# Moving steps within the group loop of a gated state-space block: kernels, coefficient spreads and mask

## The chip, the cores and the metric

The kernel runs on one core of a Trainium2 chip. The core has a matrix engine (PE, with PEld for its weight loads), a vector engine (DVE), a scalar engine (ACT), a general engine (POOL) and an engine that issues DMAs (SP); each works its own list of instructions in the order written, and they wait for one another by semaphores. The metric is the device time of one execution in microseconds, the median of the runs.

## The reference

The reference chains three residual blocks on x (16 batches of 64 tokens, width 512), each on a layer norm of x: cross-attention over 1601 context rows with one shared key and value head, a state-space block, and a mixture of low-rank maps routed to two of 32 prototypes. The change touches the state-space block alone:

```python
proj = einsum('btd,od->bto', x, W_in)            # gate, value_raw, params
value = silu(dw_bias + causal conv of value_raw, 4 taps)
dt = clip(softplus(params[..., 0] + dt_bias), DT_MIN, DT_MAX); kd = K_MAX * sigmoid(params[..., 1])
bc = einsum('bti,oi->bto', value, W_bc).reshape(B, T, 32, 4, 32)
bc = bc / (sqrt(sum(bc * bc, -1)) + EPS)         # Bz, Bx, Cz, Cx for 32 heads
def step(z, s):                                   # T = 64 steps, per head
    S = 1 / (1 + dt * kd + dt * dt * A)
    z = S * (z - dt * A * s + dt * Bz * u); s = s + dt * z + dt * Bx * u
    y = Cz . z + Cx . s
out = einsum((y + skip * value) * silu(gate), W_out)
```

## The kernel before

The state-space block is worked in two halves of 512 token columns (8 batches each, `hf`). In a half, `wide` makes the value products, then a loop runs over 8 groups (`g`) of four heads, and then come the gate and the output products. The per-step state is not carried with the values: DVE runs a recurrence of 2x2 matrices on the coefficients alone (`recur`, three small operations a step), and scales the rows of bc by its results (`vectors`), so that the output of a group is a masked 64x64 kernel for each batch and head (`kernels`) times the values (`outputs`).

**PE, the loop at lines 757 to 782.** For each group: four products `bc(g, 0..3)` of 24 matmuls each (8 blocks of the inner width, three fp16 splits), into PSUM banks 0 to 3; `outputs(g-2)` and `values(g)`, a transposition of the group's values into bank 6, both after the first product; `kernels(g-1)` after the fourth, into banks 6 and 7; then `ss(g)`, the sums of squares. `kernels` waits for `s_bt` and `s_ct` of its group, `outputs` for the mask (`s_kk`) and for `s_yv`, which DVE raises when it has read the previous outputs, `ss` for the fourth Square (`s_sq`). In some groups `later_spread` gives a unit u, and six `spread(u, m)` broadcast the coefficients of 32 steps of the recurrence into banks 6 and 7: two after the second product, four after the third. They wait for `s_utc` (bank 6 has been read) and for one another's eviction (`s_bcc`).

**ACT, the loop at lines 1022 to 1063.** First the copy of the transposed values out of bank 6 (`ut`, L1038, `s_utc`). Then for each of four products a Square into `rn` (L1043) and a copy into `raw` (L1049). A Square waits for `s_normed`, that is for DVE's multiplication by the previous group's rows, since `rn` holds them; the copies wait for `s_bt` or `s_craw` of the previous group. The spreads' evictions (L992) follow the copies of the second and the third product, and wait for the end of the unit of the recurrence whose coefficients they overwrite. Then `norm` (L1030 to L1034) makes the norm rows from the sums, and L1061 to L1063 invert the next determinant.

**SP.** For each weight chunk that has been used it loads the next two halves (L366, L367); after the second chunk of a group it stores the norm rows to DRAM and reads them back spread over partitions (L371, L374), which raises `s_rn`.

**DVE, the loop at lines 1420 to 1427.** `vectors(g)` multiplies the copied values by dt (L1402), waits for the landed rows, multiplies (L1404, `s_normed`), and makes `bt` (L1407 to L1409) and `ct` (L1411 to L1416). `chunk(g)` runs 16 steps of the recurrence of a later pass (L1302, L1304, L1307), in all groups of half 0 and the first four of half 1. Then `determinant(g+1)` (L1391 to L1393), `outputs(g-1)` (L1367, `s_yv`) and `masked(g)` (L1358, `s_kk`), which waits for `kernels(g)`.

Of the kernel before, what the change touches and what calls it, by code (L numbers as in the profile page):

```python
# [25 lines left out]
ACT = mybir.ActivationFunctionType  # L26
# [48 lines left out]
def build(nc, x_in, ctx_in, w_in, wkv_in, wp_in, proto_in, protot_in, bias_in, conv_in, dwb_in, skip_in, alog_in,  # L75
          dtb_in, temp_in, out):
    es = ExitStack()
    with es:
# [354 lines left out]
        def _(pe):  # L433
# [196 lines left out]
            def spread(u, m):  # L630

                wait(pe, s_bcc, 6 * u + m - 1)
                gp, j = divmod(m, 3)
                hf, p, th = u // SUB, u // 2 % NPASS, u % 2
                for k in range(2):
                    c0 = (PG * p + 2 * gp + k) * P
                    last = mm(ps[:, 6 + m % 2, HC * k:HC * (k + 1)], (sel_a, sel_1, sel_1)[j][0:96, c0:c0 + P],
                              pd[0:96, hf, j % 2, HC * th:HC * (th + 1)], start=True, stop=True)
                last.then_inc(s_bc, 1)
# [8 lines left out]
            for hf in range(2):  # L648
# [25 lines left out]
                def bc(g, j):  # L674

                    G = NG * hf + g
                    s = chunk_at(hf, 2 + 2 * g + j // 2)
                    if j % 2 == 0:
                        weights_there(pe, s)
                    wait(pe, s_raw, 4 * (G - 1) + j + 1)  # L680
                    if g == 0:
                        wait(pe, s_xo, 4 * hf)
                        pe.wait_ge(s_dtc, 1)
                    hi = wh[:, s % 2, :].rearrange("p (k j n) -> p k j n", k=VC, j=2)
                    lo = wl[:, s % 2, :].rearrange("p (k j n) -> p k j n", k=VC, j=2)
                    k = 0
                    for a, b in ((hi, vh), (hi, vl), (lo, vh)):
                        for c in range(VC):
                            last = mm(bank(j), a[:, c, j % 2, :], b[:, c, :], start=(k == 0), stop=(k == 3 * VC - 1))  # L689
                            k += 1  # L690
                    last.then_inc(s_bp, 1)
# [65 lines left out]
                for g in range(NG):  # L757
                    u = later_spread(hf, g)
                    bc(g, 0)
                    if g > 1:  # L760
                        outputs(g - 2)
                    values(g)
                    bc(g, 1)
                    if u is not None:
                        pe.wait_ge(s_utc, NG * hf + g + 1)
                        spread(u, 0)
                        spread(u, 1)
                    bc(g, 2)
                    if u is not None:
                        for m in range(2, 6):  # L770
                            spread(u, m)
                    bc(g, 3)
                    if hf == 0 and g == 0:
                        pe.wait_ge(s_utc, 1)
                        for m in range(6):
                            spread(1, m)
                    if u is not None:
                        pe.wait_ge(s_bcc, 6 * u + 6)
                    if g:
                        pe.wait_ge(s_utc, NG * hf + g + 1)  # L780
                        kernels(g - 1)
                    ss(g)
                for v in range(VC):
                    if v == 1:
                        outputs(NG - 2)
                    if v == 4:
                        kernels(NG - 1)
                    if v == 6:
                        outputs(NG - 1)

                    if v < 4:
                        wait(pe, s_raw, 4 * NG * (hf + 1) - 3 + v)
                    else:
                        wait(pe, s_gs, 8 * hf + v - 3)
                    wide(hf, 2 + 2 * NG, v, bank(v % 4), s_gp)
# [92 lines left out]
        def _(act):  # L888
# [111 lines left out]
            for hf in range(2):  # L1000
                def last_tap(v):

                    act.wait_ge(s_vp, 8 * hf + v + 1)
                    f(raw[:, v % 2, :], ps[:, 4 + v % 2, :], ACT.Copy, scale=conv_w[:, v, 3:4]).then_inc(s_cm, 1)

                act.wait_ge(s_wlo, PIECES)
                wait(act, s_bt, 8 * hf)
                last_tap(0)
                for v in range(VC):
                    if v + 1 < VC:  # L1010
                        last_tap(v + 1)
                    if hf == 0 and v == 0:
                        act.wait_ge(s_dt, 1)
                        f(dtt, ps[:, 0, 0:256].rearrange("p (b h) -> p b h", b=4), ACT.Copy, scale=-1.0).then_inc(s_dtc, 1)
                        for m in range(6):
                            spread(0, m)
                    act.wait_ge(s_cv, 8 * hf + v + 1)
                    f(val[:, v, :], raw[:, v % 2, :], ACT.Silu, bias=conv_b[:, v:v + 1], scale=UNS).then_inc(s_silu, 1)
                    act.wait_ge(s_silu, 8 * hf + v + 1)
                    f(vh[:, v, :], val[:, v, :], ACT.Copy, scale=XS).then_inc(s_vhi, 1)  # L1020
                nc.scalar.preload_act_table_set("natural_log_exp_and_others")
                for g in range(NG):
                    G = NG * hf + g
                    u = later_spread(hf, g)

                    def norm():

                        act.wait_ge(s_ss, G + 1)
                        wait(act, s_rn, 64 * G)
                        f(rc, ps[:, 4, :], ACT.Ln, bias=tiny[:, 0:1]).then_inc(s_lg, 1)  # L1030
                        act.wait_ge(s_lg, G + 1)
                        link(f(rc, rc, ACT.Exp, scale=0.5))
                        link(f(rc, rc, ACT.Ln, bias=tiny[:, 1:2]))
                        f(rc, rc, ACT.Exp, scale=-1.0).then_inc(s_rc, 1)  # L1034

                    act.wait_ge(s_ut, G + 1)
                    wait(act, s_yp, G - 1)
                    f(ut[g % 2], ps[:, 6, :].rearrange("p (b i) -> p b i", b=4), ACT.Copy).then_inc(s_utc, 1)  # L1038
                    for j in range(4):
                        N = 4 * G + j  # L1040
                        act.wait_ge(s_bp, N + 1)
                        wait(act, s_normed, G)
                        f(rn[:, j, :], ps[:, j, :], ACT.Square, scale=UNS).then_inc(s_sq, 1)  # L1043

                        if j < 2:
                            wait(act, s_bt, G)
                        else:
                            wait(act, s_craw, G)
                        f(raw[:, j, :], ps[:, j, :], ACT.Copy, scale=UNS).then_inc(s_raw, 1)  # L1049
                        if j == 1 and u is not None:  # L1050
                            spread(u, 0)
                            spread(u, 1)
                        if j == 2 and u is not None:
                            for m in range(2, 6):
                                spread(u, m)
                        if j == 3 and G == 0:
                            for m in range(6):
                                spread(1, m)
                    norm()
                    act.wait_ge(s_det, G + 1)  # L1060
                    link(f(d[:, 1, :], d[:, 1, :], ACT.Ln))  # L1061
                    link(f(d[:, 1, :], d[:, 1, :], ACT.Exp, scale=-1.0))
                    f(d[:, 0, :], d[:, 1, :], ACT.Copy, scale=-1.0).then_inc(s_dinv, 1)  # L1063
                for v in range(VC):
                    act.wait_ge(s_gp, 8 * hf + v + 1)
                    wait(act, s_bt, 8 * hf + 8)
                    wait(act, s_ct, 8 * hf + 8)
                    f(gate[:, v, :], ps[:, v % 4, :], ACT.Silu, scale=UNS).then_inc(s_gs, 1)
                for v in range(VC):
                    if v == 4 and hf == 0:  # L1070
                        act.wait_ge(s_gp, 8)
                        layer_norm(6, xbh)
                    act.wait_ge(s_gy, 8 * hf + v + 1)
                    f(vh[:, v, :], gtmp[:, v % 2, :], ACT.Copy, scale=XS).then_inc(s_ghi, 1)
# [22 lines left out]
        def _(dve):  # L1097
# [216 lines left out]
            for hf in range(2):  # L1314
# [105 lines left out]
                for g in range(NG):  # L1420
                    vectors(g)
                    chunk(g)
                    if g + 1 < NG:
                        determinant(g + 1)
                    if g > 0:
                        outputs(g - 1)
                    masked(g)
                outputs(NG - 1)
                for v in range(VC):
                    if v == 4 and hf == 0:  # L1430
# [134 lines left out]
```

## Time and profile before

| | |
|---|---|
| time, median of 3 runs | 1580.79 us (1580.53 to 1588.64) |
| the profiled execution, its own time | 1594.4 us |
| its span, first to last instruction | 1592.7 us |
| busy: PE, DVE, ACT, POOL | 1352.7, 1058.1, 597.6, 226.4 us |
| chain that ended last, by engine | PE 62%, DVE 21%, ACT 7%, DMA 4%, issue 4% |
| group loop of half 0, half 1 | about 777 to 1062, 1178 to 1434 us |

Busy time is the time in which an engine had an instruction at work. The chain is followed back from the last instruction, each step to what released it. In a timeline a row is a start, a length in us, the engine, the line, the operation, what it writes and reads and how many instructions were merged; in brackets stands how long the engine had been idle before it and what ended that. A product of the loop appears as two rows, 16 matmuls with the high half of the weights and 8 with the low one. The granted clock is the share of its full speed that PE was given.

### The profile page before, as it was taken

What the parts mean: (1) busy time and instruction counts of PE and PEld (TensorE: products, weight loads), DVE (VectorE), ACT (ScalarE), POOL (GpSimd) and SP (SyncE); (2) the same over time, 40 slices, a digit from 0 to 9 for tenths busy, and PEclk for the clock granted to TensorE, in tenths of its full rate; (3) what the DMA queues carried; (4) which work ended last, traced back from release to release, by engine and by line L of the source; (5) the groups of instructions that cost most, each with busy time, mean ns of one, the idle gap of its engine ahead of it and who ended that gap; (6) DMA issues with size and microseconds to landing.
All of it is one profiled execution on the core that took longest, in us unless ns stands there. A gap on an engine that the chain in (4) does not pass through costs nothing.

```text
span 1592.7 us, 28420 instructions
## 1 busy us (share of the span) xinstructions
PE 1352.7 (85%) x11346; PEld 611.3 (38%) x11346; DVE 1058.1 (66%) x2150; ACT 597.6 (38%) x855; POOL 226.4 (14%) x169
## 2 busy tenths in 40 slices
PE   4489999999999999955859898986788989997778
PEld 2123333333333333322324454443333544453333
DVE  5897667766666676466887787767554777553642
ACT  2524444444554444525423323331343332222320
POOL 5266445554520000000000000000000000000000
PEclk9769899999999999977989998997799998997879
DMA  6178655665552210000222232321113334332101
GB/s 223 62 277 295 236 190 208 214 214 188 188 183 101 104 48 1 1 27 1 80 86 87 87 114 87 117 89 54 53 63 103 114 94 113 113 114 60 57 33 47
DMA packets 52028, 180.09 MB, mean 113 GB/s; under 512 B 6432, under 2 KB 6816, under 8 KB 49888
## 3 DMA queue, kind: packets, MB, share of 16 engines
q1 hardware_dynamic: 51936, 178.80, 33.0%
q8 instruction: 65, 1.06, 0.3%
q14 instruction: 27, 0.22, 0.0%
HBM read 147.32 MB, written 31.46 MB: 112 GB/s over the span
## 4 chain that ended last, share of the span: by engine, by line
PE 62%; DVE 21%; ACT 7%; DMA 4%; issue 4%; SPq 1%; POOL 1%; DVEq 0%; ACTq 0%; POOLq 0%
PE ps L550 13%; PE ps L689 12%; PE ps L507 7%; PE ps L483 6%; PE ps L535 6%; DMA arena<-norm_rows 3%; PE ps L728 3%; PE ps L612 3%; PE ps L818 3%; DVE arena L1307 2%; DVE arena L1302 2%; PE ps L882 1%; PE ps L595 1%; DVE wst L1329 1%; DVE arena L1208 1%
## 5 line engine op out<-in xcount | busy, mean ns | idle before, releaser
L949 ACT ACTIVATE arena<-ps 128x1024 f32<-128x1024 f32 (+1 forms) x208 | 211.4, 1024 | 261.7 <-PE ps L535 260.9
L1203 DVE TENSOR_REDUCE arena<-ps 128x1 f32<-128x400 f32 (+1 forms) x512 | 259.4, 567 | 44.7 <-PE ps L507 44.0
L689 PE MATMUL ps<-arena,wh 128*128 128x512 f16 x1024 | 253.3, 404 | 10.5 <-ACT arena L1020 10.5
L689 PEld LDWEIGHTS ps<-arena,wh 128*128 128x128 f16 x1024 | 103.0, 103 | 159.2 <-issue 47.9
L550 PE MATMUL ps<-arena 128*32 128x256 f32 (+1 forms) x1664 | 139.0, 406 | 26.0 <-ACT arena L949 24.7
L507 PE MATMUL ps<-arena 96*128 96x400 f16 (+1 forms) x512 | 150.4, 363 | 0.2
L535 PE MATMUL ps<-arena 104*128 (+2 forms) x416 | 126.7, 393 | 8.7 <-DVE arena L1208 8.7
L550 PE MATMUL ps<-arena,ones 128*32 128x256 f32 (+1 forms) x1664 | 132.2, 389 | 0.0
L689 PE MATMUL ps<-arena,wl 128*128 128x512 f16 x512 | 121.0, 379 | 0.0
L426 POOL TENSOR_TENSOR wl<-wst,wh 128x1024 f16<-128x1024 f32 x52 | 111.6, 2146 | 4.3
L1404 DVE TENSOR_TENSOR wst<-wst,arena 128x2048 f32<-128x2048 f32 x16 | 36.7, 2292 | 112.5 <-DMA arena<-norm_rows 112.5
L483 PE MATMUL ps<-arena 128*64 128x400 f32 (+1 forms) x512 | 96.8, 522 | 13.1 <-issue 13.1
L1302 DVE TENSOR_TENSOR arena<-arena 128x128 f32<-128x128 f32 x256 | 74.7, 292 | 32.8 <-ACT arena L992 24.3
L1043 ACT ACTIVATE arena<-ps 128x512 f32<-128x512 f32 x64 | 38.3, 598 | 153.3 <-PE ps L689 106.4
L1185 DVE SCALAR_TENSOR_TENSOR arena<-ps,arena 32x401 f16<-32x401 f32 (+1 forms) x64 | 36.5, 571 | 85.0 <-ACT arena L941 84.7
L728 PE MATMUL ps<-arena 32*64 32x64 f32 x2048 | 72.6, 307 | 18.7 <-issue 17.5
L422 POOL TENSOR_SCALAR wh<-wst 128x1024 f16<-128x1024 f32 x52 | 54.7, 1053 | 228.0 <-DMA wst<-in_w 197.2
L507 PEld LDWEIGHTS ps<-arena 96*128 (+1 forms) x512 | 39.6, 99 | 113.8 <-DVE arena L1203 92.7
L1307 DVE TENSOR_TENSOR arena<-arena 128x128 f32<-128x128 f32 x256 | 74.7, 292 | 8.7
L728 PEld LDWEIGHTS ps<-arena 32*64 32x64 f32 x2048 | 66.9, 217 | 28.4 <-issue 24.3
L447 PE MATMUL ps<-ident,arena 128*128 128x128 f32 x112 | 26.0, 389 | 60.7 <-DVE arena L1129 60.6
L689 PEld LDWEIGHTS ps<-arena,wl 128*128 128x128 f16 x512 | 50.1, 98 | 60.4
(209 smaller groups left out, 1787.6 us busy)
## 6 DMA issues: line engine op xcount, KB each, us to landing
arena<-in_ctx SPq DMA_DIRECT2D x16, 3202.0 KB, 11.2
wst<-in_w SPq DMA_DIRECT2D x52, 512.0 KB, 7.0
wh<-w SPq DMA_DIRECT2D x46, 512.0 KB, 3.7
wl<-w SPq DMA_DIRECT2D x46, 512.0 KB, 4.5
arena<-norm_rows SPq DMA_DIRECT2D x64, 256.0 KB, 4.8
w<-wh SPq DMA_DIRECT2D x48, 256.0 KB, 3.6
w<-wl SPq DMA_DIRECT2D x48, 256.0 KB, 5.1
norm_rows<-arena SPq DMA_DIRECT2D x16, 256.0 KB, 2.0
```

The lines of the kernel that those rows point to most:

```text
L422: nc.gpsimd.tensor_scalar(wh[:, d, lo], st, WS, 0.0, ALU.mult, ALU.add).then_inc(s_whi, 1)
L426: nc.gpsimd.tensor_tensor(wl[:, d, lo], st, wh[:, d, lo], ALU.subtract).then_inc(s_wlo, 1)
L483: last = mm(o[64 * r:64 * r + 64, 0:n], wkv[:, c, :], ctx[u][:, c, k0:k0 + n], start=(c == 0), stop=(c == DC - 1))
L507: mm(o[:, 0:n], qs[0:96, bass.ds(b * 1024 + i * P, P)], ks[u][0:96, k0:k0 + n], start=True, stop=True).then_inc(s_item, 1)
L535: last = mm(ps[0:nk, 2 * s + q, :], ks[u][0:104, kt * P:kt * P + nk], qs[0:104, bass.ds(b * 1024 + q * 512, 512)], start=True, stop=True)
L550: last = mm(ps[32 * j:32 * j + 32, 4, 256 * k:256 * k + 256].rearrange("p (c t) -> p c t", c=DC), a, pr[s][0:nk, :].rearrange("p (c j t) - ...
L689: last = mm(bank(j), a[:, c, j % 2, :], b[:, c, :], start=(k == 0), stop=(k == 3 * VC - 1))
L728: last = mm(ps[T * e:T * e + T, 6 + h % 2, col:col + T], one_batch(bt[32 * h:32 * h + 32, j, :], 2 * bp + e), one_batch(ct[32 * h:32 * h + ...
L949: f(pr[s][0:nk, :].rearrange("p (q n) -> p q n", q=2), ps[0:nk, 2 * s:2 * s + 2, :], ACT.Exp, scale=SC).then_inc(s_exp, 1)
L1203: V.tensor_reduce(mxp[:, i, k:k + 1], ps[:, 5 + p % 3, 0:w], AX.X, ALU.max).then_inc(s_itemfree, 1)
L1302: V.tensor_tensor(rm.rearrange("p j (r s) -> p j r s", r=2), p_.unsqueeze(1).to_broadcast([P, 2, 2, NS]), coef[:, 0:2, k, :].unsqueeze(2). ...
L1307: V.tensor_tensor(w[:, :, t + 1, :], rm, sk[:, :, t, :], ALU.add).then_inc(s_rec, 1)
```

## The change

Three orders within the loop are changed; no operation is added or removed. On PE the first two spreads go ahead of the second product and the other four ahead of the third; `kernels(g-1)` goes ahead of the fourth product, so that `ss(g)` follows that directly; the six spreads of unit 1 in group 0 of half 0 go behind `ss`. On ACT the copy `ut` goes behind the first Square, the evictions move one product earlier, and those of unit 1 go behind `norm`. On DVE `masked(g)` goes ahead of `determinant(g+1)` and `outputs(g-1)`.

```diff
@@ PE
                     values(g)
-                    bc(g, 1)
                     if u is not None:
                         pe.wait_ge(s_utc, NG * hf + g + 1)
                         spread(u, 0)
                         spread(u, 1)
-                    bc(g, 2)
+                    bc(g, 1)
                     if u is not None:
                         for m in range(2, 6):
                             spread(u, m)
-                    bc(g, 3)
-                    if hf == 0 and g == 0:
-                        pe.wait_ge(s_utc, 1)
-                        for m in range(6):
-                            spread(1, m)
+                    bc(g, 2)
                     if u is not None:
                         pe.wait_ge(s_bcc, 6 * u + 6)
                     if g:
                         pe.wait_ge(s_utc, NG * hf + g + 1)
                         kernels(g - 1)
+                    bc(g, 3)
                     ss(g)
+                    if hf == 0 and g == 0:
+                        pe.wait_ge(s_utc, 1)
+                        for m in range(6):
+                            spread(1, m)
@@ ACT
-                    act.wait_ge(s_ut, G + 1)
-                    wait(act, s_yp, G - 1)
-                    f(ut[g % 2], ps[:, 6, :].rearrange("p (b i) -> p b i", b=4), ACT.Copy).then_inc(s_utc, 1)
                     for j in range(4):
...
                         f(rn[:, j, :], ps[:, j, :], ACT.Square, scale=UNS).then_inc(s_sq, 1)
+                        if j == 0:
+                            act.wait_ge(s_ut, G + 1)
+                            wait(act, s_yp, G - 1)
+                            f(ut[g % 2], ps[:, 6, :].rearrange("p (b i) -> p b i", b=4), ACT.Copy).then_inc(s_utc, 1)
...
-                        if j == 1 and u is not None:
+                        if j == 0 and u is not None:
                             spread(u, 0)
                             spread(u, 1)
-                        if j == 2 and u is not None:
+                        if j == 1 and u is not None:
                             for m in range(2, 6):
                                 spread(u, m)
-                        if j == 3 and G == 0:
-                            for m in range(6):
-                                spread(1, m)
                     norm()
+                    if G == 0:
+                        for m in range(6):
+                            spread(1, m)
@@ DVE
                     chunk(g)
+                    masked(g)
                     if g + 1 < NG:
                         determinant(g + 1)
                     if g > 0:
                         outputs(g - 1)
-                    masked(g)
```

## Rows read from the trace of the kernel before

**Rows 1.** PE's waits, 777 to 1476 us: total us, times, longest us.

```profile
PE ps L749 <- DVE arena L1358: 23.5, 10, 3.8
```

**Rows 2.** Timeline of PE, 896 to 972 us, a pair of groups in half 0.

```profile
896.83 1.39 PE L749 MATMUL ps<-arena 64*32 64x64 f32 x64 [3.15 <-DVE arena L1358]
...
911.75 0.38 PE L637 MATMUL ps<-arena,sel 96*128 96x256 f16 x2
...
914.30 3.62 PE L689 MATMUL ps<-arena,wh 128*128 128x512 f16 x16
...
919.57 4.64 PE L728 MATMUL ps<-arena 32*64 32x64 f32 x128
924.14 1.93 PE L699 MATMUL ps<-arena,head_of 128*32 128x512 f32 x8
...
934.16 3.63 PE L689 MATMUL ps<-arena,wh 128*128 128x512 f16 x16
...
965.41 1.39 PE L749 MATMUL ps<-arena 64*32 64x64 f32 x64 [3.45 <-DVE arena L1358]
```

**Rows 3.** Timeline of DVE, 896 to 972 us, and 1200 to 1270 us.

```profile
938.04 2.29 DVE L1404 TENSOR_TENSOR wst<-wst,arena 128x2048 f32<-128x2048 f32 x1 [5.82 <-DMA arena<-norm_rows]
...
947.68 1.22 DVE L1416 TENSOR_TENSOR arena<-arena 128x1024 f32<-128x1024 f32 x1
...
961.54 0.69 DVE L1391 TENSOR_TENSOR arena<-arena 128x512 f32<-128x512 f32 x1
...
964.13 1.22 DVE L1358 TENSOR_TENSOR arena<-ps,causal 128x1024 f32<-128x1024 f32 x1
...
1216.23 2.29 DVE L1404 TENSOR_TENSOR wst<-wst,arena 128x2048 f32<-128x2048 f32 x1 [28.14 <-DMA arena<-norm_rows]
```

**Rows 4.** Busy time by stretch: PE, PEld, DVE, ACT, POOL, granted clock, DMA.

```profile
926.10:956.30 30.20, 29.86 (x313) 15.66 (x314) 23.35 (x50) 9.50 (x16) 0.00 (x0) 0.95 0.38 114
...
1404.20:1434.00 29.80, 29.61 (x314) 15.55 (x314) 16.00 (x16) 9.38 (x16) 0.00 (x0) 0.96 0.38 116
```

**Rows 5.** Timeline of DVE, 1335 to 1500 us, end of half 1's loop.

```profile
1425.73 1.22 DVE L1416 TENSOR_TENSOR arena<-arena 128x1024 f32<-128x1024 f32 x1
```

**Rows 6.** Timeline of PE, 1335 to 1500 us: the fourth product of a group.

```profile
1422.29 3.62 PE L689 MATMUL ps<-arena,wh 128*128 128x512 f16 x16
```

**Rows 7.** Timeline of PE, 740 to 900 and 1030 to 1260 us.

```profile
836.20 0.61 PE L637 MATMUL ps<-arena,sel_a 96*128 96x256 f16 x2 [17.75 <-ACT arena L1038]
...
856.51 1.07 PE L699 MATMUL ps<-arena,head_of 128*32 128x512 f32 x8
...
1061.16 1.07 PE L699 MATMUL ps<-arena,head_of 128*32 128x512 f32 x8
...
1203.04 1.07 PE L699 MATMUL ps<-arena,head_of 128*32 128x512 f32 x8 [0.69 <-ACT arena L1043]
```

**Rows 8.** Busy time of PE alone by stretch, granted clock, DMA share, GB/s.

```profile
777.00:785.20 8.20, 8.19 (x25) 0.64 0.01 2
837.00:844.20 7.20, 7.20 (x27) 0.72 0.00 1
...
1090.70:1094.70 4.00, 4.00 (x17) 0.64 0.02 6
```

**Rows 9.** Timeline of ACT, 896 to 972 us: copy and first Square.

```profile
899.65 0.60 ACT L1038 ACTIVATE arena<-ps 128x512 f32<-128x512 f32 x1 [2.68 <-PE ps L709]
902.32 0.60 ACT L1043 ACTIVATE arena<-ps 128x512 f32<-128x512 f32 x1 [2.07 <-DVE wst L1404]
```

**Rows 10.** Timeline of ACT, 740 to 900 us: spreads of unit 1, norm, next Square.

```profile
803.09 3.25 ACT L992 ACTIVATE arena<-ps 128x512 f32<-128x512 f32 x6
...
808.91 0.63 ACT L1034 ACTIVATE arena<-arena 128x512 f32<-128x512 f32 x1
...
836.57 0.60 ACT L1043 ACTIVATE arena<-ps 128x512 f32<-128x512 f32 x1 [0.43 <-DVE wst L1404]
```

## The prediction, made before the changed kernel was run

> **What bounds the kernel now.** I read the 40 slices of the page first, to find the stretch: the changed loop runs twice, about 777 to 1062 us (half 0, token batches 0 to 7) and 1178 to 1434 us (half 1). Then the waits of PE by line, which show that in these stretches PE's largest single kind of wait is the `outputs` matmuls (L749) on the mask (L1358) [rows 1]. Then the timelines of PE, DVE and ACT over one pair of groups, 896 to 966 us, to see what ends last. I call a group of the loop a *spread group* if it carries the six coefficient spreads (g = 1, 3, 5, 7 in half 0; g = 1, 3 in half 1), and otherwise a *plain group*; a length is always from the end of one `ss` to the end of the next.
>
> In half 0 a pair takes 68.58 us (the outputs start at 896.83 and again at 965.41 [rows 2]). The chain of the pair is: `outputs` 896.83, the spread group's products, kernels and `ss` until 924.14 + 1.93 = 926.07 [rows 2]; the norm rows land and DVE multiplies at 938.04; `ct` is ready at 947.68 + 1.22 = 948.90; the recurrence runs to 961.54, determinants from there, the mask at 964.13 [rows 3]; PE's outputs are released, after a wait of 3.45. The plain group between has PE busy 29.86 of 30.20 us [rows 4]. So PE has about 3.4 us to spare in a pair of 68.6, and none in the last groups of half 1, which have no recurrence: 29.61 busy of 29.80 [rows 4].
>
> The number that decides is the latency from the end of `ss` to what the next group needs: 938.04 - 926.07 = 12.0 us until the rows have landed, 948.90 - 926.07 = 22.8 us until `ct` is there [rows 2, 3]. The same in half 1: from 1404.20 to 1425.73 + 1.22 is 22.75 [rows 4, 5].
>
> **Kernels ahead of the fourth product.** `kernels(g-1)` waits for `ct` of g-1. Today it stands behind four products; the fourth begins at 1422.29, 18.1 us after `ss` ended [rows 6], so it would end 23.3 after it, and `ct`, at 22.8, is there just in time. The change asks for `ct` at 18.1 and PE stands 4.7 us. Queued behind that wait on PE: the fourth product, `ss`, and with `ss` the norm, the DMAs and the next `ct`, so it is a closed loop, no slack that is used up once. ACT's last Square waits for the fourth product and DVE's mask for the kernels. The plain group becomes: 22.8, kernels 4.57 (919.57 to 924.14), fourth product, a new gap of 0.7 before `ss`, since ACT's Square of that product no longer lies under the kernels (half 1's first group has that order already and shows 0.69 [rows 7]), and `ss`, 1.07 after a product [rows 7] and 1.93 after kernels [rows 2].
> The fourth product runs after a stall and the small kernels. At the full clock a product takes 5.2 (914.30 to 919.57 is 5.27 with the gap [rows 2]). Half a product, 12 matmuls, behind a stall and kernels took 4.0 in place of 2.6, with a granted clock of 0.64 [rows 8]: I take 5.2 + 1.4 = 6.6. Bounds: 5.2 (no loss) and 7.2 (the whole product of 837.0 to 844.2, clock 0.72 [rows 8]).
> Sum: 22.8 + 4.6 + 6.6 + 0.7 + 1.1 = 35.8 us, between 34.4 and 37.2 (with 7.2 and 1.9 it is 37.2), where now it is 29.8.
>
> **Spreads around the second product, the copy behind the first Square.** ACT works its queue in order. Now the copy of the transposed values (`ut`, L1038) is its first step in the group: it ran at 899.65, while the Square of product one followed only at 902.32, released by DVE's L1404, the multiplication with the previous group's landed rows [rows 9]. The change puts the copy behind that Square, and the spreads, which wait for the copy (`s_utc`, bank 6), ahead of product two. So PE can't go on with product two before the rows of the previous group have landed: 12.0 + 2.3 (L1404 [rows 3]) + 0.5 Square + 0.6 copy + 0.2 for two handoffs = 15.6 us after `ss`. PE is at that point after 934.16 - 926.07 = 8.1 [rows 2]: a stall of 7.5. What such an order costs the trace shows once: at 836.20 PE had stood 17.75 for that same copy, which ACT held behind an earlier wait [rows 7]. Queued behind the stall: products two to four, kernels and `ss`.
> From there: two spreads 0.45; product two after a stall, 7.2 or 8.2 (837.0 to 844.2, 777.0 to 785.2 [rows 8]), middle 7.7; the four other spreads, two of which wait for ACT, 911.75 to 914.30, 2.55 [rows 2]; product three 5.2; kernels 4.6 (`ct` at 22.8 is long there); product four 5.2 and 0.85, the price that the kernels now lay on `ss` (1.93 against 1.07); gap 0.7; `ss` 1.1. Sum 15.6 + 0.45 + 7.7 + 2.55 + 5.2 + 4.6 + 6.05 + 0.7 + 1.1 = 43.9. Bounds: 42.5 (7.2 and 5.2) and 46.4 (8.2, 7.2 and 1.9). The pair is 79.7, against 68.6.
>
> **Mask ahead of the determinants.** It brings the mask 964.13 - 961.54 = 2.6 us forward [rows 3], but `outputs` on PE also waits for `s_yv`, which DVE raises after its own `outputs`, and that now stands behind mask and determinants. The three steps end when they did. Cost and gain nothing; moreover DVE, idle 5.8 before the rows [rows 3], is no longer what ends last: `outputs` comes at 8 us after `ss` or later, and the mask is done by then. The determinant, now behind the wait for the kernels, is needed by ACT only after the next norm; hidden.
>
> **First group of half 0.** The six spreads of unit 1 go behind `ss` and the norm. Evictions start at 803.09, six take 3.25 (to 806.34), and `ss` with the norm took from there to 808.91 + 0.63 = 809.54 [rows 10]. Turned round, the evictions, and with them the second recurrence of 25 us on which DVE's chain hangs, end 3.2 to 3.6 later. In group 1 the copy then waits for the Square (836.57 [rows 10]): 836.57 + 3.6 + 0.5 + 0.6 + 0.1 = 841.4, 5.1 after the 836.20 of now. From the first spread to the end of `ss` it took 856.51 + 1.07 - 836.20 = 21.4 [rows 7] and will take 43.9 - 15.6 = 28.3. Together + 12.0 (10.2 to 14.5).
>
> **Queues.** SP's order does not change. The load of the next weights now starts (at the end of product four) closer to the norm's store; half 1's first group has just this order, and its rows landed 1216.23 - 1204.11 = 12.1 after `ss` [rows 3, 7], so nothing is added. POOL does nothing here.
>
> **Sum.** Half 0: `ss` of groups 1 to 7 lay 1062.23 - 857.58 = 204.65 apart [rows 7]; three pairs of 79.7 are 239.1, + 34.5, and with the first group + 46.5. Half 1: from 1204.11 to 1434.00 is 229.9 [rows 4, 7]; two spread groups and five plain ones are 2 x 43.9 + 5 x 35.8 = 266.8, + 36.9. What follows the last `ss` keeps its order. Together + 83.4 in the profiled execution, 1594.4 us. That is 13.6 above the median, 1580.79; scaled, + 82.7, so **1663 us**. With all low bounds + 63 (1644), with all high ones + 108 (1688).
>
> **Rivals.**
> *The slack takes it* (6%). The recurrence chain sets the pair of half 0, and the stalls fall into PE's spare time; only the first group (12.0) and the three last groups of half 1 (3 x 6.0) pay: 1610. For it: PE's wait of 3.45 per pair. Against: 4.7 + 7.5 is more than 3.45, and both stalls delay the `ss` from which the chain starts.
> *Faster* (4%). If PE's `outputs` were released by the mask alone, and `ct` and the copy were there when asked for, each long wait of L749 would shrink by 2.6; 23.5 us at most 3.8 each [rows 1] are some six, so 15.6 less: 1565. It decides where `s_yv` and `ct` come before the mask; the rows have `ct` 4.7 too late. Half of this chance lies within 0.5% of now, where part of it is given back.
> *Colder* (6%). Each stall leaves the next product wholly at 1.2 GHz: 10.4 in place of 6.6 (eight plain groups) and of 7.7 (six spread groups), 30 + 16 = 46 more: 1709. For it: the clock of 0.64 over a whole first product [rows 8]; against: the whole products behind a stall took 7.2 and 8.2, where 10.4 is wholly cold. The Trainium skill, "TensorE: Matmul & The Clock Gate", section "Loop structure matters more than you think", says that matmuls parted by long waits run cold; the rows agree in part, with 0.64 and 0.72 over a product behind a stall. If the whole product ran so, the time would be this rival's.
>
> **How the numbers follow.** The forecast, two new stalls in a closed loop, has 84%. The range 1640 to 1690 takes in its bounds and leaves the rivals out. A measurement tells about 0.5% (8 us) from no change. Slower: 84 + 6 + 6 = 96%; faster 2%; within 0.5% 2%.
>
> **What would show it.** After: PE idle before the kernels in plain groups, some 4.7, put down to DVE (L1416's place) or as issue; PE idle before the first spread of a spread group, some 7.5, released by ACT's copy; 0.7 before each `ss`; plain groups of 36 and spread groups of 44 us; no waits of `outputs` on the mask. It is wrong if the copy comes before the rows land, if `ct` needs less than 18 us, or if products after a stall run at full clock.

## The result, and the profile after

The changed kernel takes 1671.45 us (median; 1661.09 to 1676.36) where the kernel before takes 1583.72 beside it: a ratio of 1.0543, 95% interval 1.0499 to 1.0587, slower by 88 us. The prediction was 1663 with a range of 1640 to 1690. The profiled execution took 1676.36 us, its span is 1674.7, 82.0 longer than that of before; the predicted sum for the profiled execution was 83.4.

The ends of `ss` cut both spans into the same stretches:

| stretch | before | after | change | predicted |
|---|---|---|---|---|
| start to first product of half 0 | 777.0 | 771.2 | -5.8 | none |
| from there to `ss` of group 1 | 80.6 | 93.7 | +13.1 | +12.0 |
| `ss` 1 to `ss` 7, half 0 | 204.7 | 242.4 | +37.7 | +34.5 |
| to the first product of half 1 | 115.9 | 113.2 | -2.8 | none |
| to `ss` of group 0, half 1 | 25.9 | 25.7 | -0.2 | none |
| `ss` 0 to `ss` 7, half 1 | 229.9 | 269.1 | +39.2 | +36.9 |
| to the end | 158.7 | 159.4 | +0.7 | none |

The first line is code that the change doesn't touch; in the other executions profiled here the first product starts anywhere between 761 and 777 us. The three stretches with a predicted change grew by 90.0 us, not by 83.4. That the two spans differ by 82.0, so near to the sum, is therefore partly luck: 5.8 us of it arose ahead of the loop.

PE's waits, 777 to 1560 us (total us, times, longest), answer to rows 1. The changed file has shifted lines: L1040 is the first Square, L1044 the copy, L1359 the mask, L1368 DVE's outputs, L1405 the multiplication with the landed rows, L1417 the last step of `ct`.

```profile
PE ps L637 <- ACT arena L1044: 64.8, 6, 23.6
PE ps L728 <- DVE arena L1417: 39.5, 8, 5.3
...
PE ps L699 <- ACT arena L1040: 11.0, 16, 0.7
...
PE ps L749 <- DVE arena L1368: 2.6, 1, 2.6
```

The wait on the mask that stood first in rows 1 (23.5 us) is gone. One wait of the outputs is left, 2.6 us at the end of half 0, and it is for DVE's own outputs. In its place stand the spreads, which wait for ACT's copy in all six spread groups; the kernels, which wait for `ct` in all eight plain groups; and 0.7 us before each of the 16 `ss`. Together this is 115 us of waiting; the kernel before had 18.4 us of these kinds, 17.7 ahead of one spread and 0.7 ahead of one `ss`.

The timeline of PE through a plain group and a spread group of half 0 shows each of them (compare rows 2):

```profile
944.53 1.07 PE L699 MATMUL ps<-arena,head_of 128*32 128x512 f32 x8 [0.69 <-ACT arena L1040]
...
961.95 1.89 PE L689 MATMUL ps<-arena,wl 128*128 128x512 f16 x8
968.82 4.64 PE L728 MATMUL ps<-arena 32*64 32x64 f32 x128 [4.97 <-DVE arena L1417]
973.39 6.04 PE L689 MATMUL ps<-arena,wh 128*128 128x512 f16 x16
979.27 1.89 PE L689 MATMUL ps<-arena,wl 128*128 128x512 f16 x8
981.85 1.06 PE L699 MATMUL ps<-arena,head_of 128*32 128x512 f32 x8 [0.69 <-ACT arena L1040]
...
998.62 0.61 PE L637 MATMUL ps<-arena,sel_a 96*128 96x256 f16 x2 [7.94 <-ACT arena L1044]
...
999.45 4.99 PE L689 MATMUL ps<-arena,wh 128*128 128x512 f16 x16
1004.28 1.89 PE L689 MATMUL ps<-arena,wl 128*128 128x512 f16 x8
```

From the end of `ss` at 945.60 the kernels start 23.2 us later (predicted 22.8), after a stall of 4.97 (predicted 4.7). From the next `ss`, 982.91, the first spread starts 15.7 us later (predicted 15.6), after a stall of 7.94 (predicted 7.5).

The timelines of DVE and of ACT in the same stretch say what each of the two waited for:

```profile
957.70 2.29 DVE L1405 TENSOR_TENSOR wst<-wst,arena 128x2048 f32<-128x2048 f32 x1 [12.80 <-DMA arena<-norm_rows]
...
967.34 1.22 DVE L1417 TENSOR_TENSOR arena<-arena 128x1024 f32<-128x1024 f32 x1
...
981.19 1.22 DVE L1359 TENSOR_TENSOR arena<-ps,causal 128x1024 f32<-128x1024 f32 x1
982.34 0.68 DVE L1392 TENSOR_TENSOR arena<-arena 128x512 f32<-128x512 f32 x1
...
984.26 0.74 DVE L1368 SCALAR_TENSOR_TENSOR arena<-arena,skip,ps 128x512 f32<-128x512 f32 x1
```

```profile
997.48 0.60 ACT L1040 ACTIVATE arena<-ps 128x512 f32<-128x512 f32 x1 [9.90 <-DVE wst L1405]
997.98 0.59 ACT L1044 ACTIVATE arena<-ps 128x512 f32<-128x512 f32 x1
```

DVE, whose recurrence set the pair before (rows 3), now sits idle for 12.8 us waiting for the rows. The rows landed 12.1 us after `ss` (957.70 against 945.60), as before. ACT makes the copy at 997.98, right behind a Square that stood 9.9 us for those rows.

### The profile page after: what moved, and what is told of

Same layout as the page of the kernel before. It is cut to its first block, busy times and chain, and to the rows that moved or that the text cites. A ratio compares the mean times of both kernels' runs of the same rounds, so it can differ in the third digit from the quotient of the medians.

```text
span 1674.7 us, 28405 instructions
## 1 busy us (share of the span) xinstructions
PE 1360.8 (81%) x11346; PEld 612.5 (37%) x11346; DVE 1057.5 (63%) x2150; ACT 595.9 (36%) x855; POOL 226.6 (14%) x169
## 4 chain that ended last, share of the span: by engine, by line
PE 61%; DVE 17%; ACT 9%; DMA 7%; issue 3%; SPq 1%; POOL 1%; DVEq 0%; ACTq 0%; POOLq 0%
PE ps L689 13%; PE ps L550 12%; PE ps L507 6%; PE ps L483 6%; PE ps L535 6%; DMA arena<-norm_rows 5%; PE ps L728 4%; PE ps L818 2%; PE ps L612 2%; DVE wst L1405 2%; DMA norm_rows<-arena 2%; PE ps L882 1%; PE ps L595 1%; PE ps L466 1%; DVE wst L1330 1%
## 5 line engine op out<-in xcount | busy, mean ns | idle before, releaser
L689 PE MATMUL ps<-arena,wh 128*128 128x512 f16 x1024 | 268.7, 422 | 10.6 <-ACT arena L1020 10.6
L1040 ACT ACTIVATE arena<-ps 128x512 f32<-128x512 f32 x64 | 38.3, 599 | 388.0 <-PE ps L689 259.2
L689 PEld LDWEIGHTS ps<-arena,wh 128*128 128x128 f16 x1024 | 106.4, 107 | 162.6 <-issue 59.8
L1405 DVE TENSOR_TENSOR wst<-wst,arena 128x2048 f32<-128x2048 f32 x16 | 36.7, 2291 | 194.8 <-DMA arena<-norm_rows 194.8
L483 PE MATMUL ps<-arena 128*64 128x400 f32 (+1 forms) x512 | 97.1, 523 | 13.1 <-issue 13.1
L1303 DVE TENSOR_TENSOR arena<-arena 128x128 f32<-128x128 f32 x256 | 74.7, 292 | 38.3 <-ACT arena L992 29.9
L507 PEld LDWEIGHTS ps<-arena 96*128 (+1 forms) x512 | 39.4, 98 | 112.9 <-DVE arena L1204 93.7
## 6 DMA issues: line engine op xcount, KB each, us to landing
arena<-in_ctx SPq DMA_DIRECT2D x16, 3202.0 KB, 11.2
```

What stands on the lines that cost most here:

```text
L483: last = mm(o[64 * r:64 * r + 64, 0:n], wkv[:, c, :], ctx[u][:, c, k0:k0 + n], start=(c == 0), stop=(c == DC - 1))
L507: mm(o[:, 0:n], qs[0:96, bass.ds(b * 1024 + i * P, P)], ks[u][0:96, k0:k0 + n], start=True, stop=True).then_inc(s_item, 1)
L1303: V.tensor_tensor(rm.rearrange("p j (r s) -> p j r s", r=2), p_.unsqueeze(1).to_broadcast([P, 2, 2, NS]), coef[:, 0:2, k, :].unsqueeze(2). ...
L1405: V.tensor_tensor(raw, raw, rn, ALU.mult).then_inc(s_normed, 1)
```

## The experiments

The theory after the result: there are two closed loops, each from one `ss` to the next. One runs through the landed rows, `ct` and the kernels, which the fourth product now follows; the other through the landed rows, the first Square, the copy and the spreads. Three rivals: only one of the two carries the loss; the mask's new place gives something back; or the first group and the copy cost on their own. Ratios are to runs of the kernel before on the same chip.

**Kernels back behind the fourth product**, all else as changed:

```diff
+                    bc(g, 3)
                     if u is not None:
                         pe.wait_ge(s_bcc, 6 * u + 6)
                     if g:
                         pe.wait_ge(s_utc, NG * hf + g + 1)
                         kernels(g - 1)
-                    bc(g, 3)
                     ss(g)
```

> The changed kernel, with the kernels put back behind the fourth product; spreads, copy, mask and first group stay as changed. Theory (two separate closed loops, one through ct for the kernels, one through the landed rows for the copy): plain groups return to about 30 us, spread groups stay at 43, the 0.7 us gap before ss goes; half 0 +27, half 1 +6, so about 1617 us. Rival A (all of the loss hangs on the kernels' wait for ct): back to the kernel before, 1584. Rival B (all hangs on the copy): stays at 1671.

1618.72 us, ratio 1.0236 (1.0196 to 1.0275). The plain groups are 30.0 to 30.5 us again (35.0 for the first after the recurrence has ended, 34.5 in the kernel before), the spread groups stay at 41.8 to 43.2. PE's waits, 777 to 1560 us:

```profile
PE ps L637 <- ACT arena L1044: 42.2, 6, 24.1
...
PE ps L749 <- DVE arena L1368: 18.7, 6, 4.1
```

The waits of the kernels for `ct` are gone, those for the copy stay, and the outputs wait again, now for DVE's own outputs (L1368). Neither loop carries all of the loss: rivals A and B both fall.

**Kernels alone ahead of the fourth product**, all else as before:

```diff
-                    bc(g, 3)
-                    if hf == 0 and g == 0:
...
                     if g:
                         pe.wait_ge(s_utc, NG * hf + g + 1)
                         kernels(g - 1)
+                    bc(g, 3)
+                    if hf == 0 and g == 0:
...
                     ss(g)
```

> The kernel before, with only the kernels put ahead of the fourth product. Theory: every group's length becomes rows landed + ct + kernels + fourth product + gap + ss, some 36 us, in plain and in spread groups; in half 0 that takes up the slack that a pair has (68.6 becomes 72), in half 1 it is paid in full; half 0 +14, half 1 +25: about 1622 us, between 1610 and 1628. Rival (the parts add up: each costs the same with or without the other): 1671 less what the spreads' move alone costs (33) = 1638.

1634.79 us, ratio 1.0329 (1.0298 to 1.0359): 52 us, above the expected 26 to 44 and near the rival by which the parts add up (1638). Three groups of half 0 by stretch (PE, PEld, DVE, ACT, POOL, granted clock, DMA), and the waits of the kernels and of the spreads, 777 to 1560 us:

```profile
881.40:919.10 37.70, 33.15 (x325) 16.84 (x325) 26.09 (x62) 12.33 (x22) 0.00 (x0) 0.86 0.30 91
919.10:956.20 37.10, 31.34 (x314) 16.15 (x314) 27.28 (x64) 9.39 (x16) 0.00 (x0) 0.86 0.30 94
956.20:994.00 37.80, 33.38 (x325) 16.88 (x326) 26.27 (x66) 12.44 (x22) 0.00 (x0) 0.86 0.30 91
```

```profile
PE ps L728 <- DVE arena L1416: 40.2, 8, 5.4
...
PE ps L637 <- ACT arena L992: 17.8, 13, 2.7
...
PE ps L728 <- ACT arena L992: 4.1, 6, 0.7
```

All groups, plain and spread, from group 2 of half 0 and group 1 of half 1 on, have nearly the same length, 36.8 to 38.1; but it is 37.5 and not 36, and a pair of half 0 is 74.8, not 72. In the plain groups this is the loop through `ct`. In the spread groups PE waits last for the spreads' evictions (L992), and the kernels start 23.7 to 24.5 us after `ss`, when `ct` is already there. So the slack of half 0 takes up less than I had reckoned. This run and the one before it, 1.0329 and 1.0236, multiply to 1.0573, within the interval of the whole change: the two loops add up. In a plain group only the first binds, in a spread group the second is the longer one, and there the kernels' new place cost almost nothing to begin with in half 0 (38.0, 38.3 and 37.0 us before, 37.7, 37.8 and 38.1 here), since waits for the evictions take the place of the wait on the mask.

**Copy back ahead of the first Square**, all else as changed:

```diff
+                    act.wait_ge(s_ut, G + 1)
+                    wait(act, s_yp, G - 1)
+                    f(ut[g % 2], ps[:, 6, :].rearrange("p (b i) -> p b i", b=4), ACT.Copy).then_inc(s_utc, 1)
                     for j in range(4):
...
-                        if j == 0:
-                            act.wait_ge(s_ut, G + 1)
-                            wait(act, s_yp, G - 1)
-                            f(ut[g % 2], ps[:, 6, :].rearrange("p (b i) -> p b i", b=4), ACT.Copy).then_inc(s_utc, 1)
```

> The changed kernel, with ScalarE's copy of the transposed values put back ahead of the first Square; all else stays as changed. Theory: the stall of 8 us before the first spread goes, but only about 3 us of each of six spread groups comes back, since the third spread waits for an eviction that ScalarE can make only behind the raw copy, which waits for bt (3.7 us after the rows are multiplied); TensorE stalls there instead: about 1653 us. Rival (the copy's place is the whole price of the spreads' move): 8 us of each spread group comes back, 1671 - 48 = 1623.

1663.36 us, ratio 1.0493 (1.0455 to 1.0530), against 1.0543 for the whole change: some 8 us come back where 18 were expected, and the intervals overlap. PE, then ACT, in one spread group:

```profile
987.74 0.39 PE L637 MATMUL ps<-arena,sel_a 96*128 96x256 f16 x2 [0.71 <-ACT arena L1038]
...
988.18 3.62 PE L689 MATMUL ps<-arena,wh 128*128 128x512 f16 x16
...
998.87 0.61 PE L637 MATMUL ps<-arena,sel 96*128 96x256 f16 x2 [5.34 <-ACT arena L992]
...
1001.72 5.15 PE L689 MATMUL ps<-arena,wh 128*128 128x512 f16 x16
```

```profile
997.73 0.60 ACT L1049 ACTIVATE wst<-ps 128x512 f32<-128x512 f32 x1 [3.00 <-DVE arena L1409]
998.22 1.08 ACT L992 ACTIVATE arena<-ps 128x512 f32<-128x512 f32 x2
```

The stall has moved as the theory says: the first spread waits 0.71, the third 5.34, for an eviction that stands behind the raw copy, which stands for `bt` (L1409). What I missed is that the slow clock moves with it: product two is now quick (its first 16 matmuls take 3.62 us), product three slow (5.15). The rival, that the copy's place is the whole price, falls.

**Copy alone behind the first Square**, spreads, kernels and mask as before:

```diff
-                    act.wait_ge(s_ut, G + 1)
-                    wait(act, s_yp, G - 1)
-                    f(ut[g % 2], ps[:, 6, :].rearrange("p (b i) -> p b i", b=4), ACT.Copy).then_inc(s_utc, 1)
                     for j in range(4):
...
+                        if j == 0:
+                            act.wait_ge(s_ut, G + 1)
+                            wait(act, s_yp, G - 1)
+                            f(ut[g % 2], ps[:, 6, :].rearrange("p (b i) -> p b i", b=4), ACT.Copy).then_inc(s_utc, 1)
```

> The kernel before, with only ScalarE's copy of the transposed values put behind the first Square; spreads, kernels and mask stay where they were. Theory: the copy alone is cheap; product two lies ahead of the spreads, so TensorE asks for the copy at 13.3 us after ss or, behind the wait on the mask, at 16.7, where it is ready at 15.6; only the first groups of the halves pay, 1 to 2 us each: about 1586. Rival (the copy's place is what costs, wherever the spreads are): 2.3 us in each of six spread groups, with a cold product behind it, about 1600.

1582.99 us, ratio 1.0001 (0.9977 to 1.0024), against 1586 by the theory and 1600 by the rival. PE waits for the copy in the two first spread groups of the halves alone; the wait on the mask (L1359 there) is about what it was:

```profile
PE ps L749 <- DVE arena L1359: 21.7, 9, 3.4
PE ps L637 <- ACT arena L1044: 21.5, 2, 18.0
```

So the copy's new place alone costs nothing, and by the run before, its old place gives little of the loss back. That leaves the spreads ahead of product two, because whatever they need of ACT comes behind the landed rows.

**First group alone**: the six spreads of unit 1 behind `ss` and the norm, all else as before:

```diff
@@ PE
-                    if hf == 0 and g == 0:
-                        pe.wait_ge(s_utc, 1)
-                        for m in range(6):
-                            spread(1, m)
...
                     ss(g)
+                    if hf == 0 and g == 0:
+                        pe.wait_ge(s_utc, 1)
+                        for m in range(6):
+                            spread(1, m)
@@ ACT
-                        if j == 3 and G == 0:
-                            for m in range(6):
-                                spread(1, m)
                     norm()
+                    if G == 0:
+                        for m in range(6):
+                            spread(1, m)
```

> The kernel before, with only the six spreads of unit 1 in group 0 of half 0 put behind ss and the norm (TensorE and ScalarE). Theory: the second unit of the recurrence starts 3.2 to 3.6 us later, and all that follows; ss of group 0 ends 2.8 us earlier in the same step, so the length from ss of group 0 to ss of group 1 goes from 50.9 to about 57; about 3.5 us on the whole, 1587. Rival (the recurrence has room, the landed rows or the first product are later): no change, 1583.

1583.00 us, ratio 1.0013 (0.9986 to 1.0040): it can't tell 3.5 us from none. The trace does better, from the first product to the first spread of group 1:

```profile
764.47 5.30 PE L689 MATMUL ps<-arena,wh 128*128 128x512 f16 x16 [5.28 <-ACT arena L1020]
...
826.32 0.61 PE L637 MATMUL ps<-arena,sel_a 96*128 96x256 f16 x2 [17.37 <-ACT arena L1038]
```

61.85 us, against 836.20 - 777.01 = 59.19 before [rows 7, 8]: 2.7 more, a little less than the 3.2 to 3.6 of the prediction, and the length from `ss` 0 to `ss` 1 went from 50.9 to 56.8.

**Mask alone ahead of determinant and outputs**, and **outputs and mask both ahead of the determinant**:

```diff
                     chunk(g)
+                    masked(g)
                     if g + 1 < NG:
                         determinant(g + 1)
                     if g > 0:
                         outputs(g - 1)
-                    masked(g)
```

> The kernel before, with only the mask put ahead of determinant and outputs on VectorE. Theory: outputs on TensorE also waits for VectorE's own outputs, which now ends where the mask ended: nothing gained in the pairs, at most 2 to 3 us at the end of half 0; 1581 to 1585 us. Rival (the mask alone releases TensorE): about 2.6 us for each of six long waits, 1568.

```diff
                     chunk(g)
-                    if g + 1 < NG:
-                        determinant(g + 1)
                     if g > 0:
                         outputs(g - 1)
                     masked(g)
+                    if g + 1 < NG:
+                        determinant(g + 1)
```

> The kernel before, with VectorE's outputs and mask both ahead of the determinant. Theory (the wait of TensorE's outputs ends with the later of mask and outputs, and that is what sets the pair): 1.9 us for each pair, and some of the slow clock behind the wait; about 10 us less than before, 1574. Rival (something else is just as late, the landed rows or the spreads' evictions): no gain, 1584.

The mask alone: 1582.19 us, ratio 0.9989 (0.9966 to 1.0012). PE's outputs wait as long as ever, only now for DVE's outputs (L1367) in place of the mask:

```profile
PE ps L749 <- DVE arena L1367: 21.8, 9, 4.0
```

Both ahead: 1564.63 us, ratio 0.9874 (0.9845 to 0.9903), 20 us less than before, where I had expected 10. PE in a spread group, half 0:

```profile
946.37 1.39 PE L749 MATMUL ps<-arena 64*32 64x64 f32 x64 [1.48 <-DVE arena L1358]
947.69 1.25 PE L709 MATMUL ps<-ident,arena 128*64 128x128 f32 x16
948.87 3.63 PE L689 MATMUL ps<-arena,wh 128*128 128x512 f16 x16
952.34 1.89 PE L689 MATMUL ps<-arena,wl 128*128 128x512 f16 x8
```

The wait has gone from 3.45 to 1.48, about the 1.9 that were expected. The rest is product two, 948.87 to 954.06, 5.2 us at the full clock; in the kernel before, behind the wait of 3.45, the same product took 6.3 (968.36 to 974.67, granted clock 0.82). A spread group of half 0 is 34.3 to 35.0 us against 37.0 to 38.3.

**The recurrence split**, 12 steps, outputs and mask, 4 steps, determinant, PE and ACT as before (`chunk` now takes its first step and the number of steps and returns whether the group has any; FIRST_STEPS is 12); and then **the evictions of the first two spreads right behind the first Square** as well:

```diff
-                    chunk(g)
-                    if g + 1 < NG:
+                    more = chunk(g, 0, FIRST_STEPS)
+                    if not more and g + 1 < NG:
                         determinant(g + 1)
                     if g > 0:
                         outputs(g - 1)
                     masked(g)
+                    if more:
+                        chunk(g, FIRST_STEPS, CHUNK - FIRST_STEPS)
+                        if g + 1 < NG:
+                            determinant(g + 1)
```

> The kernel before, with VectorE's 16 steps of the recurrence split: 12 steps, then outputs and mask, then 4 steps, then the determinant. Theory: the mask is ready before TensorE asks for it; the wait of 3.4 us in each pair goes with the slow start of the product behind it, some 5 us for each of 3.5 pairs and the like in half 1: 1556 to 1565 us. Rival (the recurrence chain sets the pair by itself, the mask is only its last link): at most 2 us a pair, 1574.

```diff
                         f(rn[:, j, :], ps[:, j, :], ACT.Square, scale=UNS).then_inc(s_sq, 1)
+                        if j == 0 and u is not None:
+                            spread(u, 0)
+                            spread(u, 1)
...
-                        if j == 1 and u is not None:
-                            spread(u, 0)
-                            spread(u, 1)
```

> The split recurrence (12 steps, outputs and mask, 4 steps, determinant), and ScalarE's evictions of the first two spreads moved from behind the second raw copy to right behind the first Square; TensorE's order is that of the kernel before. Theory: what TensorE still waits for in a spread group is the evictions, 2.1 and 0.9 us, since ScalarE makes them only behind the raw copy that waits for bt; the first two come some 4.5 us earlier, the wait of 2.1 goes, that for the last two (0.9) stays, and the cold start of the next product shrinks: about 3 us in each of five spread groups less than the split alone, 1548 to 1556 us. Rival (the recurrence starts no earlier and sets the length): the same as the split alone, 1564.

The split: 1564.01 us, ratio 0.9860 (0.9832 to 0.9889), at the upper end of the expected 1556 to 1565. The outputs no longer wait for DVE at all, but the time is that of the simpler order, whose interval it overlaps. With the evictions moved: 1563.75 us, ratio 0.9872 (0.9841 to 0.9902), nothing more, against an expected 8 to 16 us. The waits of the spreads for their evictions, 777 to 1440 us, with the split and then with both:

```profile
PE ps L638 <- ACT arena L993: 15.1, 13, 2.6
```

```profile
PE ps L638 <- ACT arena L993: 15.9, 8, 3.7
```

Fewer waits, each longer, the same sum: the last two spreads now wait for what the first two waited for, an ACT that stands behind DVE's steps on the landed rows. All three orders are faster than the kernel before by some 1.3%. The spreads of the simple order waited 11.7 us for their evictions; in the split they wait 15.1, and the product behind such a wait is slow (973.30 to 980.75, 7.5 us, granted clock 0.70). Whether this is all that keeps the split from gaining more stays open.

## Why the prediction held, and where a size was off

*Kernels ahead of the fourth product.* The mechanism was right: a stall of 4.97 where 4.7 was forecast, a gap of 0.69 where 0.7 was, and `ss` 1.07. The term that was mis-sized is the fourth product, which I put at 6.6 with 7.2 as its bound. Product four of a plain group and product two of a spread group, PE alone (busy, granted clock, DMA share, GB/s); the last line is a product four of a spread group, with no stall ahead of its kernels:

```profile
973.39:981.16 7.77, 7.77 (x28) 0.68 0.00 0
999.45:1006.00 6.55, 6.55 (x25) 0.79 0.00 0
...
1505.64:1513.53 7.89, 7.89 (x28) 0.67 0.00 0
1281.20:1286.60 5.40, 5.39 (x28) 1.00 0.00 0
```

The eight fourth products took 6.8 to 7.9, 7.4 in the mean, and the plain groups 36.9 in place of 35.8: 0.8 of the 1.1. Most of the rest is `ct`: the kernels start 23.2 us after `ss` in the mean, not 22.8. I had scaled half a product, whose last four matmuls already ran at the full clock (1.03 us, from 1093.81), and taken the second half as quick; here the first 16 matmuls take 6.04 us where 3.62 is quick. And the bound came from a product with no small kernels ahead of it. The last line is not the rule either: of the five fourth products in the spread groups behind the first, none with a stall ahead of its kernels, three ran at the full clock and two took 7.05 and 6.4 us (clock 0.76 and 0.83).

*Spreads around the second product.* The copy came 15.7 us after `ss` (15.6), the stall was 7.94 (7.5), 8.2 in the mean of the five groups behind the first. Product two took 6.2 to 7.7, 6.7 in their mean, where I had taken 7.7; the groups are 43.2 in the mean (43.9). Both sizes were off by about 1 us, in opposite senses: eight plain groups gave 9 us more and five spread groups 3 us less, which is the difference in the lines of half 0 and half 1. That they cancel in part is luck.

*The clock.* Over the product behind a stall the granted clock is 0.67 to 0.79 in these rows: part of it ran at 1.2 GHz and the rest at 2.4. That is some 1.0 to 2.7 us behind each stall and no product was wholly cold, so the third rival (10.4 us a product) did not come. The Trainium skill, "TensorE: Matmul & The Clock Gate", section "Loop structure matters more than you think", has matmuls behind a long wait run cold. The 0.67 behind a stall of about 5 us and the kernels agrees for about two thirds of a product's time, the 0.79 behind a stall of 7.94 us for less than half (estimates, from the mean clock over these rows and its two levels). Against the kernel before, the clock is the smaller part: in the three stretches with a predicted change PE's busy time grew by 11.2 us (466.3 to 477.5) of the 90.0, and the rest is waiting.

*Mask ahead of the determinants.* That it gains nothing in the pairs was right, and the run with the mask alone shows it with the reason given, `s_yv`. A small term was missed: the end of half 0 is 2.8 us shorter in the changed kernel. The mask's place is not shown to be the reason: from the last `ss` of half 0 to the first of half 1 it takes 141.9 us before and 138.9 after, but 139.6 with the kernels alone moved and 141.1 with the mask alone. The cause stays open.

*First group.* + 13.1 against + 12.0; the first spread of group 1 came 836.20 - 777.01 = 59.2 us after the first product before and 64.5 after (835.69 - 771.20), 5.3 more, forecast 5.1.

*The rivals.* "The slack takes it" is out, also for each loop alone. The expectation of the kernels alone, a pair of 72, fell too (74.8). It had no such slack in it but two groups of 36, so it fell by the term that the prediction mis-sized: the fourth products of that run took 7.1 to 7.9 us. "Faster" is out as the change stands; its condition, that the outputs are released by mask and `s_yv` together ahead of the determinant, is what the faster order supplies.

## What to carry to other kernels

In a software pipeline, measure the latency from a stage's end to the value that the next turn asks for, and lay it against the work that stands ahead of the asking instruction; here 22.8 us against 18.1 and 15.6 against 8.1 gave both stalls to within a microsecond (4.7 and 7.5 forecast, 4.9 and 8.2 in the mean). A step that is moved earlier on one engine takes its whole wait with it, and on an in-order queue everything behind it: the copy was harmless behind the Square as long as no one asked for it before the rows landed. Before a step is moved ahead to release another engine, list all the semaphores that engine waits for; the mask alone gained nothing, the mask with the outputs 1.3%.

## What was not expected of the hardware

A stall can cost more than its own length, by what the clock does behind it: behind a wait of 1.48 us on PE the next product ran its 24 matmuls in 5.2 us, behind 3.15 to 3.45 us it took 6.0 to 6.6, behind 5 us and the small kernels 6.8 to 7.9. But the length of the wait alone does not give the price. Behind 7.9 to 8.9 us product two took 6.2 to 7.7; in the kernel before, product two behind a wait of 1.18 us took 6.6 (1350.09 to 1356.68, granted clock 0.78), where product one had run slow as well.

The clock also falls with no wait at all. In the kernel before, `ss` took 1.93 us in place of 1.07 in eight of the fourteen groups in which it stands behind the small kernels, and product one behind it could be slow, though PE was busy throughout:

```profile
1332.65 4.62 PE L728 MATMUL ps<-arena 32*64 32x64 f32 x128
1337.20 1.94 PE L699 MATMUL ps<-arena,head_of 128*32 128x512 f32 x8
1339.07 5.42 PE L689 MATMUL ps<-arena,wh 128*128 128x512 f16 x16
```

Over these kernels the granted clock was 0.86, over `ss` 0.50, over the product (1339.07 to 1346.21) 0.74. So part of the price of the kernels' new place is moved and not new: the kernel before paid it behind `ss`. The order with outputs and mask ahead of the determinant gained some 1.7 times what the shorter waiting alone gives: in the three stretches of the table with a predicted change it is 16 us shorter than the kernel before, of which 6.6 is PE's busy time.
